# Block-diagonal queries of a self-attention stage: from GpSimd, tile by tile, to ScalarE, 512 tokens at a time

## The chip, the cores and the metric

One core of one Trainium2 chip. The metric is the device time of one launch in microseconds (us), the median over several executions.

## The reference, cut to what matters

One decoder layer on 2048 tokens (32 sequences of 64) of width 256, all in float32: self-attention, cross-attention, and a mixture of 64 experts with 6 chosen per token and a shared expert; each is followed by a residual sum and a layer norm. The change lies in the self-attention (16 heads of 16):

```python
q = split(hidden_states @ Wq.T + bq)
k = split(hidden_states @ Wk.T + bk)
v = split(hidden_states @ Wv.T + bv)
scores = jnp.einsum('bhsd,bhtd->bhst', q, k)
bias = alibi_slopes[:, None, None] * rel
scores = (scores + bias[None]) / math.sqrt(HD)
scores = 30.0 * jnp.tanh(scores / 30.0)
scores = jnp.where(causal[None, None], scores, -jnp.inf)
probs = jax.nn.softmax(scores, axis=-1)
ctx = jnp.einsum('bhst,bhtd->bhsd', probs, v)
...
x = _layernorm(x + ctx @ Wo.T + bo)
```

## The kernel before, in words

The five engines each run an instruction list of their own, written out by hand, and meet at semaphores. The work has three stages, one after the other: self-attention, cross-attention with routing and the shared expert beside it, and the routed experts with the final sum. The time line of the stages, in the profiled execution: self-attention to about 171 us, cross-attention to about 350 us, experts to the end.

A **tile** is 128 tokens, that is two sequences; there are 16. A **group** is 512 tokens, that is 4 tiles. Every query and key of one group comes as four "chunks" (two for queries, two for keys; a chunk holds 128 of the 256 features, on partitions, by 512 tokens). TensorE computes a chunk by `qk_chunk` (L689, two passes of a float32 product over the two halves of the width) and ScalarE takes it out of PSUM by `qk_in` (L513), adding the bias, into `qT` or `kT`, which lie in `reg_qk`. Values come a tile at a time: `v_tile` (L695), taken out by `v_in` (L520).

The scores of a tile (`scores_of`, L721) multiply the keys of 4 heads (64 partitions) with **block-diagonal queries** `qdiag`: for each of 4 heads `h` in such a group of partitions there is a copy of the queries in which all partitions that belong to other heads are zero. GpSimd makes these copies: `diagonals(j)` (L425) multiplies the 128 tokens of tile `j` in `qT` by the 0/1 column `head[:, h]`, once for each of the 4 values of `h`. Each covers both halves of the width (128 partitions x 256 elements). Three tiles of them (`QR = 3`) fit in `reg_q`; tile `j` takes the place of tile `j-3`.

Each engine runs through steps `i` = -3 to 16. What a step holds, in the order of each engine's list:

- **TensorE** (`self_step`): values with probabilities `pv(i)` (L732); one chunk of queries or keys of a later group (up to step 8); turn of the context `tr(i)` (L747); one `v_tile` (up to step 8); output projection `o(i)` (L764); scores of tile `i+2` (L721).
- **VectorE**: scores of `i+1` plus position bias into `prob` (L1054); softmax division of the context `i` (L1066, L1068); causal mask of `i+1` (L1074); layer norm result `x1(i-1)` (L1078); residual sum and statistics of `i` (L1084 to L1088). At steps 1, 5, 9 it adds a bias to the rows of the next group (L1047), and at step 14 it clears part of `reg_qk` for the cross-attention (L1093).
- **ScalarE**: tanh (L533) and exp (L536) of tile `i+1`; eviction of the turned context `i` (L541); eviction of the step's chunk (L513) and of its value tile (L520, two instructions).
- **GpSimd**: `norm(i)`, the Newton steps of the layer norm's inverse root (L102 to L106), then `diagonals(i+3)`; at steps 1, 3, 5, 7 a copy for the cross-attention's values (L438), at step 8 it clears part of `wring` (L461), upon which SyncE's queue may load the first tile of cross-attention keys (L340).

A chunk for group `n` and position `m` is made in step `4n - 7 + m`. Group 0 and its four value tiles are made before the steps begin, in eight different PSUM banks; from then on all chunks use bank 2.

The lines that matter in the loop, from GpSimd's list:

```python
for i in range(NT):
    norm(i)
    if i + QR < NT:
        diagonals(i + QR)
```

and from TensorE's `scores_of(j)`:

```python
pe.wait_ge(qd_in, QH * (j + 1))
pe.wait_ge(qk_ev, 4 * (j // GROUP) + 4)
wait(pe, biased, j)
```

Of the kernel before, what the change touches and what calls it, by code (L numbers as in the profile page):

```python
# [18 lines left out]
ALU = mybir.AluOpType  # L19
ACT = mybir.ActivationFunctionType  # L20
# [5 lines left out]
P = 128  # L26
D = 256
KC = D // P
B, S = 32, 64
T = B * S  # L30
NT = T // P
# [5 lines left out]
QH, XHT = RT // HD, RT // XD  # L37
# [17 lines left out]
GROUP = 4  # L55
N512 = 512


def wait(eng, sem, value):

    if isinstance(value, int) and value <= 0:
        return
    eng.wait_ge(sem, value)
# [45 lines left out]
def decoder(nc, x, xT, ctxT, ctx, wqT, wkT, wvT, woT, bq, bk, bv, bo, slopes, gwT, wgu, wdn, wsgu, wsda, wsdb, out):  # L109
    with ExitStack() as stack:  # L110
        def sb(name, shape, dt=F32):
            return stack.enter_context(nc.sbuf_tensor(name, shape, dt))

        def sem(name):
            return stack.enter_context(nc.semaphore(name))
# [6 lines left out]
        ps = stack.enter_context(nc.psum_tensor("ps", [P, 8, N512], F32))  # L122
# [12 lines left out]
        reg_qk = sb("reg_qk", [P, 2 * KC * T])  # L135
        qT = reg_qk[:, 0:KC * T].rearrange("p (c t) -> p c t", c=KC)
        kT = reg_qk[:, KC * T:].rearrange("p (c t) -> p c t", c=KC)
# [6 lines left out]
        NQ = 2 * KC * 8 * P  # L144
        QR = 3
        NQD = QR * KC * QH * P
        reg_q = sb("reg_q", [P, NQ + 2 * KC * P])
        qdiag = reg_q[:, 0:NQD].rearrange("p (r c h t) -> p r c h t", r=QR, c=KC, h=QH)
        at = [0]
# [26 lines left out]
        bv_sb, bo_sb = sb("bv_sb", [P, 2]), sb("bo_sb", [P, D])  # L176
        head, head2 = sb("head", [P, QH]), sb("head2", [P, 2 * QH])
        sl_sb = sb("sl_sb", [P, H])
# [58 lines left out]
        qk_mm, qk_ev, v_mm, v_ev = sem("qk_mm"), sem("qk_ev"), sem("v_mm"), sem("v_ev")  # L237
        qd_in, heads, bo_mm, zeros = sem("qd_in"), sem("heads"), sem("bo_mm"), sem("zeros")
        sc_mm, biased, tanhed, exped, masked = sem("sc_mm"), sem("biased"), sem("tanhed"), sem("exped"), sem("masked")
# [48 lines left out]
        def shared_at(i):  # L288

            n, f = divmod(i - GROUP - 2, GROUP)  # L290
            return (n, f) if 0 <= n < GM else (-1, -1)

        def there(i, shift=0):

            return not isinstance(i, int) or 0 <= i + shift < NT
# [3 lines left out]
        def _(sp):  # L299
            def columns_in(n):  # L300
                cols512 = slice(n * N512, (n + 1) * N512)
                sp.dma_start(xT_sb[:, :, cols512], xT[:, :, cols512]).then_inc(l_xT[n], 16)

            sp.dma_start(wq_sb[:], wqT).then_inc(l_wq, 16)
            columns_in(0)
            sp.dma_start(wk_sb[:], wkT).then_inc(l_wk, 16)
            sp.dma_start(bq_sb[:], bq).then_inc(l_bqk, 16)
# [85 lines left out]
        def _(pool):  # L393
# [24 lines left out]

            def diagonals(j):

                r = j % QR
                pool.wait_ge(qk_ev, 4 * (j // GROUP) + KC)
                wait(pool, sc_mm, j - QR + 1)
                for h in range(QH):
                    g.tensor_scalar(qdiag[:, r, :, h, :], qT[:, :, j * P:(j + 1) * P], head[:, h:h + 1], None,  # L425
                                    ALU.mult).then_inc(qd_in, 1)

            def norm(n):
# [15 lines left out]
            pool.wait_ge(c_pool, 6)  # L444
            pool.wait_ge(heads, 1)
            for j in range(QR):
                diagonals(j)

            for i in range(NT):
                norm(i)  # L450
                if i + QR < NT:
                    diagonals(i + QR)
                if i == 1:
                    pool.wait_ge(l_ctx, 32)
                if i % 2 and i < 8:
                    pool.wait_ge(qd_in, QH * (i + QR + 1))
                    context_values(i // 2)
                    pool.wait_ge(xinit, 2 + i // 2 + 1)
                if i == 8:
                    pool.wait_ge(xinit, 6)  # L460
                    g.memset(wring[:, 0:XK], 0.0).then_inc(xz[0], 1)  # L461
# [45 lines left out]
        def _(sc):  # L507
            a = nc.scalar
            def qk_in(n, m, bank):
                dst, b = ((qT, bq_sb), (kT, bk_sb))[m // KC]  # L510
                c = m % KC
                sc.wait_ge(qk_mm, 4 * n + m + 1)
                a.activation(dst[:, c, n * N512:(n + 1) * N512], ps[:, bank, :], ACT.Identity,  # L513
                             bias=b[:, c:c + 1]).then_inc(qk_ev, 1)

# [32 lines left out]
            sc.wait_ge(l_bqk, 32)  # L548
            for m in range(2 * KC):
                qk_in(0, m, m)  # L550
            sc.wait_ge(vinit, 3)
# [132 lines left out]
        def _(pe):  # L684
            mm = pe.matmul
            def qk_chunk(n, m, bank):
                w, c = (wq_sb, wk_sb)[m // KC], m % KC
                for k in range(KC):
                    last = mm(ps[:, bank, :], w[:, k, c * P:(c + 1) * P], xT_sb[:, k, n * N512:(n + 1) * N512],  # L689
                              start=(k == 0), stop=(k == KC - 1))  # L690
                last.then_inc(qk_mm, 1)
# [6 lines left out]

            pe.wait_ge(l_wq, 16)
            pe.wait_ge(l_xT[0], 16)  # L700
            for m in range(2 * KC):
                if m == KC:
                    pe.wait_ge(l_wk, 16)
                qk_chunk(0, m, m)
# [3 lines left out]
            pe.wait_ge(const, 3)  # L708
            pe.wait_ge(qk_ev, 4)

            def scores_of(j):
                q = j % QR
                pe.wait_ge(qd_in, QH * (j + 1))
                pe.wait_ge(qk_ev, 4 * (j // GROUP) + 4)
                wait(pe, biased, j)
                for c in range(KC):
                    for g in range(2):
                        half = slice(g * RT, (g + 1) * RT)
                        for b in range(2):
                            t = slice(b * S, (b + 1) * S)  # L720
                            last = mm(ps[t, g, c * QH * S:(c + 1) * QH * S], kT[half, c, j * P + b * S:j * P + (b + 1) * S],  # L721
                                      qdiag[half, q, c, :, t], start=True, stop=True)
                last.then_inc(sc_mm, 1)

            def self_step(i, r):
# [12 lines left out]
                if n < T // N512:  # L738
                    if m == 0:
                        pe.wait_ge(l_xT[n], 16)  # L740
                    pe.wait_ge(qk_ev, 4 * n + m)
                    qk_chunk(n, m, 2)
# [271 lines left out]
        def _(ve):  # L1014
# [9 lines left out]
            con.then(v.tensor_reduce(head2[:], ident[:].rearrange("p (g e) -> p g e", g=2 * QH), AX, ALU.add))  # L1024
            con.then(v.tensor_tensor(head[:], head2[:, 0:QH], head2[:, QH:2 * QH], ALU.add))
            ve.sem_inc(heads, 1)
            ve.wait_ge(iotas, 3)
            con.then(v.tensor_copy(rel[:], rel_i[:]))
# [20 lines left out]
            def self_step(i, r):  # L1049
# [41 lines left out]
                if i == NT - 2:  # L1091
                    ve.wait_ge(qd_in, QH * NT)
                    v.memset(reg_qk[:, 0:XK], 0.0).then_inc(xz[1], 1)  # L1093
# [310 lines left out]
```

## Time and profile before

| | |
|---|---|
| time, median of 3 runs | 815.96 us (810.26 to 819.54) |
| the profiled execution's own time | 814.35 us |
| its span, first to last instruction | 812.6 us |
| TensorE busy over the span | 715.8 us (88%) |
| VectorE busy | 508.8 us (63%) |
| ScalarE busy | 278.2 us (34%) |
| GpSimd busy | 453.6 us (56%) |
| mean granted TensorE clock | 0.914 of full speed |

Busy shares are means over three stages with different limits, so they don't say what limits the self-attention; its own rows do. Matmuls are pipelined: the start of one group of matmuls and the start of the next give the time that the group took, which is a little less than the duration shown beside it.

### The profile page before, as it was taken

To read this page: it belongs to the slowest core of one execution; us is meant where nothing else is said; L and a number is where in the kernel's file an instruction comes from. 1 tells how busy PE (TensorE), PEld (TensorE's weight loads), DVE (VectorE), ACT (ScalarE), POOL (GpSimd) and SP (SyncE) were. 2 spreads that over 40 slices of the span, in tenths; PEclk is the share of its full clock that TensorE was granted. 3 is DMA by queue.
4 is the path that set the end of the run, shared out by engine and by line. 5 is a ranking of instruction groups with operands and counts; after the bars stand their busy time and mean duration, and the time that the engine had idled before them with its cause. 6 is when DMAs were issued, how large, how long until landed. Compare 5 with 4: busy or idle time off the path is not lost.

```text
span 812.6 us, 17778 instructions
## 1 busy us (share of the span) xinstructions
PE 715.8 (88%) x4648; PEld 481.1 (59%) x4649; DVE 508.8 (63%) x1665; ACT 278.2 (34%) x569; POOL 453.6 (56%) x573
## 2 busy tenths in 40 slices
PE   6988767768989999988799999999999999997484
PEld 3555444435655665755566666666666666665373
DVE  6455554656987878865556666666666666664264
ACT  3544332314556576462022222222222222221012
POOL 7277888621477766677255556655566555563300
PEclk9978875558989999999999999999999999998798
DMA  8533023003245252252278888888888899884584
GB/s 232 148 111 109 21 92 118 0 14 125 75 160 188 96 192 71 83 184 90 83 168 208 187 212 211 214 211 210 208 205 201 207 205 207 204 187 74 129 258 157
DMA packets 96653, 123.04 MB, mean 151 GB/s; under 512 B 10976, under 2 KB 76736, under 8 KB 96448
## 3 DMA queue, kind: packets, MB, share of 16 engines
q0 software_dynamic: 23616, 30.69, 20.5%
q1 hardware_dynamic: 35488, 52.83, 19.4%
q10 hardware_dynamic: 37472, 38.59, 17.1%
q8 instruction: 37, 0.61, 0.3%
q14 instruction: 40, 0.33, 0.1%
HBM read 71.33 MB, written 50.73 MB: 150 GB/s over the span
## 4 chain that ended last, share of the span: by engine, by line
PE 71%; DVE 9%; POOL 7%; issue 6%; DMA 3%; ACT 2%; SPq 1%; DVEq 1%; POOLq 0%; ACTq 0%
PE ps L947 18%; PE ps L966 13%; PE ps L957 5%; PE ps L823 5%; POOL reg_q L425 4%; PE ps L689 4%; PE ps L937 3%; PE ps L792 3%; PE ps L812 3%; PE ps L832 3%; PE ps L801 3%; PE ps L1002 2%; PE ps L721 2%; DMA wring<-acc_d 2%; PE ps L732 2%
## 5 line engine op out<-in xcount | busy, mean ns | idle before, releaser
L492 POOL DMA_INDIRECT acc_d<-reg_q,toks x132 | 205.2, 1555 | 164.3 <-DVE reg_q L1295 129.9
L947 PE MATMUL ps<-wring,reg_q 128*128 x528 | 180.6, 465 | 1.0 <-DVE reg_q L1265 1.0
L966 PE MATMUL ps<-wring,reg_q 88*128 x528 | 137.4, 382 | 0.7 <-ACT reg_q L641 0.6
L966 PEld LDWEIGHTS ps<-wring,reg_q 88*128 88x128 f32 x528 | 100.1, 191 | 38.1 <-issue 5.8
L475 POOL DMA_INDIRECT rows_d<-x_sb,slot x96 | 93.7, 976 | 37.9 <-issue 26.2
L947 PEld LDWEIGHTS ps<-wring,reg_q 128*128 128x128 f32 x528 | 91.1, 193 | 29.8 <-issue 2.3
L641 ACT ACTIVATE reg_q<-ps 88x256 f32<-88x256 f32 x132 | 50.2, 380 | 136.3 <-PE ps L957 112.1
L645 ACT ACTIVATE reg_q<-ps 128x176 f32<-128x176 f32 x132 | 41.9, 318 | 139.1 <-PE ps L947 139.0
L1265 DVE COPY reg_q<-ps 128x256 f32<-128x256 f32 x132 | 56.1, 425 | 48.7 <-PE ps L937 44.4
L1295 DVE TENSOR_SCALAR reg_q<-ps,wcol 128x256 f32<-128x256 f32 x132 | 63.8, 484 | 33.4 <-PE ps L966 33.4
L1275 DVE TENSOR_TENSOR reg_q<-reg_q,ps 128x176 f32<-128x176 f32 x132 | 44.6, 338 | 49.9 <-ACT reg_q L645 49.7
L425 POOL TENSOR_SCALAR reg_q<-reg_qk,head 128x256 f32<-128x256 f32 x64 | 71.0, 1124 | 8.6 <-ACT reg_qk L513 5.1
L957 PE MATMUL ps<-ident,reg_q 128*88 128x128 f32 x264 | 56.0, 294 | 7.1 <-issue 4.4
L957 PEld LDWEIGHTS ps<-ident,reg_q 128*88 128x88 f32 x264 | 22.1, 124 | 49.6 <-DVE reg_q L1275 44.6
L937 PE MATMUL ps<-ident,reg_q 128*128 128x128 f32 x264 | 50.9, 275 | 0.0
L823 PE MATMUL ps<-reg_v,wsgu_sb 128*128 128x512 f32 (+1 forms) x96 | 46.4, 630 | 0.8 <-DVE off L1171 0.8
L102 POOL TENSOR_SCALAR ltmp<-lmv 128x1 f32<-128x1 f32 x32 | 6.0, 188 | 73.3 <-DVE lmv L1133 37.9
L812 PEld LDWEIGHTS ps<-xval,prob 128*64 128x64 f32 x1024 | 34.0, 143 | 18.9 <-ACT prob L569 15.7
L533 ACT ACTIVATE prob<-prob 128x1024 f32<-128x1024 f32 x16 | 16.9, 1057 | 74.3 <-DVE prob L1054 74.3
L721 PE MATMUL ps<-reg_q,reg_qk 64*64 64x256 f32 x256 | 24.4, 512 | 19.2 <-POOL reg_q L425 19.2
L563 ACT ACTIVATE reg_v<-reg_v 128x1024 f32<-128x1024 f32 x32 | 33.7, 1053 | 20.9 <-DVE reg_v L1106 20.7
L1104 DVE TENSOR_REDUCE xmax<-ps 128x16 f32<-128x1024 f32 x32 | 39.2, 1224 | 2.5 <-PE ps L792 2.2
(202 smaller groups left out, 1158.7 us busy)
## 6 DMA issues: line engine op xcount, KB each, us to landing
wring<-in_wgu SPq DMA_DIRECT2D x64, 352.0 KB
reg_q<-rows_d ACTq DMA_DIRECT2D x134, 136.0 KB, 3.1
wring<-in_wdn SPq DMA_DIRECT2D x64, 176.0 KB
rows_d<-pad ACTq DMA_DIRECT2D x4, 2176.0 KB, 8.1
acc_d<-pad ACTq DMA_DIRECT2D x4, 2176.0 KB
wring<-acc_d SPq DMA_DIRECT2D x16, 512.0 KB, 4.8
acc_d<-reg_q,toks POOLq DMA_INDIRECT x132, 4.6
xT_sb<-in_xT SPq DMA_DIRECT2D x4, 512.0 KB, 7.1
```

The source lines that it names most:

```text
L425: g.tensor_scalar(qdiag[:, r, :, h, :], qT[:, :, j * P:(j + 1) * P], head[:, h:h + 1], None, ALU.mult).then_inc(qd_in, 1)
L475: g.indirect_dma_start(out=rows_d[:, :], out_offset=bass.IndirectOffsetOnAxis(ap=slot[:, 8 * j + k:8 * j + k + 1], axis=0), in_=x_sb[:, j, ...
L492: g.indirect_dma_start(out=acc_d[:, :], out_offset=bass.IndirectOffsetOnAxis(ap=toks[:, q:q + 1], axis=0), in_=y_sb[:, q, :], in_offset=No ...
L641: a.activation(actT[0:FH, r, :], ps[0:FH, 4 + r, 0:2 * P], ACT.Copy).then_inc(b_actT, 1)
L812: last = mm(ps[b * S:(b + 1) * S, 6, (8 * c + n) * 18:(8 * c + n + 1) * 18], xpT[:, c, n * P + b * S:n * P + (b + 1) * S], xval[:, 2 * i + ...
L823: last = mm(ps[0:m, bank + u, :], wsgu_sb[:, k, u * SF + f0:u * SF + f0 + m], x2T[:, k, n * N512:(n + 1) * N512], start=(k == 0), stop=(k ...
L937: last = pe.transpose(ps[:, r, c * P:(c + 1) * P], xg[:, q, c * P:(c + 1) * P], ident[:])
L947: last = mm(ps[:, 2 + r, 0:2 * F], xgT[:, r, c * P:(c + 1) * P], wring[:, bass.ds(w_slot * W_SLOT + c * 2 * F, 2 * F)], start=(c == 0), st ...
L957: last = pe.transpose(ps[0:FH, 4 + r, c * P:(c + 1) * P], act[:, r, c * FH:(c + 1) * FH], ident[:])
L966: last = mm(ps[:, 6 + r, 0:D], actT[0:FH, r, c * P:(c + 1) * P], wring[0:FH, bass.ds(slots[0] * W_SLOT + WGU + c * D, D)], start=(c == 0), ...
L1265: v.tensor_copy(xgT[:, r, :], ps[:, r, 0:D]).then_inc(b_xgT, 1)
L1295: v.tensor_scalar(y_sb[:, q, :], ps[:, 6 + r, 0:D], wcol[:, r:r + 1], None, ALU.mult).then_inc(b_y, 1)
```

## The change

The first product to leave PSUM is now the block-diagonal one. For a query chunk ScalarE runs four activations (one for each `h`) over 512 tokens instead of one, each with a column `head[:, h]` as scale and `bqh[:, c, h]` (the bias times that column) as bias, straight into `qdiag`. `qT`, GpSimd's `diagonals` and the semaphore `qd_in` are gone. `qdiag` now has two buffers of a whole group each, one in `reg_qk` where `qT` was and one in `reg_q`. In each group the two key chunks come first, then the two query chunks. For group 0 VectorE evicts one of the two key chunks and one of the two query chunks (five instructions), so that the two engines share them. `wk` is loaded ahead of `wq`.

```diff
-        QR = 3
-        qdiag = reg_q[:, 0:NQD].rearrange("p (r c h t) -> p r c h t", r=QR, c=KC, h=QH)
+        qdiag = [a[:, 0:NQ].rearrange("p (c h t) -> p c h t", c=KC, h=QH) for a in (reg_qk, reg_q)]
...
+        def evicted(n, m):
+            return (1 + QH) * (2 * n - 1) + (0, 1, 2, 2 + QH, 2 + 2 * QH)[m]
...
+            sp.dma_start(wk_sb[:], wkT).then_inc(l_wk, 16)
+            columns_in(0)
             sp.dma_start(wq_sb[:], wqT).then_inc(l_wq, 16)
-            columns_in(0)
-            sp.dma_start(wk_sb[:], wkT).then_inc(l_wk, 16)
...
-            def diagonals(j):
-                r = j % QR
-                pool.wait_ge(qk_ev, 4 * (j // GROUP) + KC)
-                wait(pool, sc_mm, j - QR + 1)
-                for h in range(QH):
-                    g.tensor_scalar(qdiag[:, r, :, h, :], qT[:, :, j * P:(j + 1) * P], head[:, h:h + 1], None,
-                                    ALU.mult).then_inc(qd_in, 1)
...
-            pool.wait_ge(heads, 1)
-            for j in range(QR):
-                diagonals(j)
             for i in range(NT):
                 norm(i)
-                if i + QR < NT:
-                    diagonals(i + QR)
...
             def qk_in(n, m, bank):
-                dst, b = ((qT, bq_sb), (kT, bk_sb))[m // KC]
                 c = m % KC
                 sc.wait_ge(qk_mm, 4 * n + m + 1)
-                a.activation(dst[:, c, n * N512:(n + 1) * N512], ps[:, bank, :], ACT.Identity,
-                             bias=b[:, c:c + 1]).then_inc(qk_ev, 1)
+                if m < KC:
+                    a.activation(kT[:, c, n * N512:(n + 1) * N512], ps[:, bank, :], ACT.Identity,
+                                 bias=bk_sb[:, c:c + 1]).then_inc(qk_ev, 1)
+                    return
+                wait(sc, sc_mm, GROUP * (n - 1))
+                for h in range(QH):
+                    a.activation(qdiag[n % 2][:, c, h, :], ps[:, bank, :], ACT.Identity,
+                                 bias=bqh[:, c, h:h + 1], scale=head[:, h:h + 1]).then_inc(qk_ev, 1)
...
-            for m in range(2 * KC):
-                qk_in(0, m, m)
+            qk_in(0, 0, 0)
+            sc.wait_ge(heads, 1)
+            qk_in(0, KC, KC)
...
-                w, c = (wq_sb, wk_sb)[m // KC], m % KC
+                w, c = (wk_sb, wq_sb)[m // KC], m % KC
...
-            pe.wait_ge(qk_ev, 4)
+            pe.wait_ge(qk_ev, 1 + QH)
+            pe.wait_ge(qk_dve, 1 + QH)
             def scores_of(j):
-                q = j % QR
-                pe.wait_ge(qd_in, QH * (j + 1))
-                pe.wait_ge(qk_ev, 4 * (j // GROUP) + 4)
+                n, tok = j // GROUP, j % GROUP * P
+                pe.wait_ge(qk_ev, evicted(n, 4))
                 wait(pe, biased, j)
...
-                                      qdiag[half, q, c, :, t], start=True, stop=True)
+                                      qdiag[n % 2][half, c, :, tok + b * S:tok + (b + 1) * S], start=True, stop=True)
...
-                    pe.wait_ge(qk_ev, 4 * n + m)
+                    pe.wait_ge(qk_ev, evicted(n, m))
...
+            ve.wait_ge(l_bqk, 32)
+            con.then(v.tensor_tensor(bqh[:], bq_sb[:].unsqueeze(2).to_broadcast([P, KC, QH]),
+                                     head[:].unsqueeze(1).to_broadcast([P, KC, QH]), ALU.mult))
             ve.sem_inc(heads, 1)
+            ve.wait_ge(qk_mm, 2)
+            v.tensor_scalar(kT[:, 1, 0:N512], ps[:, 1, :], bk_sb[:, 1:2], None, ALU.add).then_inc(qk_dve, 1)
+            ve.wait_ge(qk_mm, 2 * KC)
+            for h in range(QH):
+                v.tensor_scalar(qdiag[0][:, 1, h, :], ps[:, 2 * KC - 1, :], head[:, h:h + 1], bqh[:, 1, h:h + 1],
+                                ALU.mult, ALU.add).then_inc(qk_dve, 1)
...
                 if i == NT - 2:
-                    ve.wait_ge(qd_in, QH * NT)
                     v.memset(reg_qk[:, 0:XK], 0.0).then_inc(xz[1], 1)
```

## Rows read from the trace of the kernel before

**Rows 1.** Waits of 38 to 160 us: who for whom, us in total, times, longest.
```profile
PE ps L721 <- POOL reg_q L425: 19.2, 7, 4.1
```
**Rows 2.** Page, GpSimd's copies: count, busy us, mean ns, idle before.
```profile
L425 POOL TENSOR_SCALAR reg_q<-reg_qk,head 128x256 f32<-128x256 f32 x64 | 71.0, 1124 | 8.6 <-ACT reg_qk L513 5.1
```
**Rows 3.** Chain that ended last, one round: start us, us, what.
```profile
57.32 0.44 DVE lstats L1086
...
61.30 4.66 POOL reg_q L425 x4
66.00 1.98 PE ps L721 x16
```
**Rows 4.** Timeline of TensorE, steps 1 to 3.
```profile
42.02 1.13 PE L764 MATMUL ps<-wo_sb,cbuf 128*128 128x256 f32 x4
46.59 1.99 PE L721 MATMUL ps<-reg_q,reg_qk 64*64 64x256 f32 x16 [3.44 <-POOL reg_q L425]
...
50.36 3.78 PE L689 MATMUL ps<-xT_sb,wq_sb 128*128 128x512 f32 x4
...
56.70 1.09 PE L721 MATMUL ps<-reg_q,reg_qk 64*64 64x256 f32 x16
...
61.73 1.13 PE L764 MATMUL ps<-wo_sb,cbuf 128*128 128x256 f32 x4
```
**Rows 5.** Timeline of VectorE and ScalarE, step 3.
```profile
57.88 1.21 DVE L1054 TENSOR_TENSOR prob<-ps,bias 128x1024 f32<-128x1024 f32 x1
...
59.12 1.06 ACT L533 ACTIVATE prob<-prob 128x1024 f32<-128x1024 f32 x1 [2.38 <-DVE prob L1054]
...
61.57 0.68 ACT L513 ACTIVATE reg_qk<-ps,bk_sb 128x512 f32<-128x512 f32 x1
62.14 0.79 ACT L520 ACTIVATE reg_v<-ps 64x256 f32<-64x256 f32 x2
...
63.90 0.18 DVE L1088 BATCH_NORM_AGGREGATE lmv<-lstats 128x2 f32<-128x6 f32 x1
```
**Rows 6.** Timeline of ScalarE near the end: evictions with two column operands.
```profile
784.54 0.56 ACT L669 ACTIVATE prob<-ps,fnm,frs 128x256 f32<-128x256 f32 x1
...
790.40 1.02 ACT L669 ACTIVATE prob<-ps,fnm,frs 128x256 f32<-128x256 f32 x2 [5.31 <-DVE fnm L1349]
```
**Rows 7.** Timeline of TensorE, steps 9 to 15 and the end.
```profile
117.58 2.08 PE L764 MATMUL ps<-wo_sb,cbuf 128*128 128x256 f32 x4 [1.52 <-ACT cbuf L541]
122.80 1.99 PE L721 MATMUL ps<-reg_q,reg_qk 64*64 64x256 f32 x16 [3.15 <-POOL reg_q L425]
...
132.16 1.99 PE L721 MATMUL ps<-reg_q,reg_qk 64*64 64x256 f32 x16 [1.46 <-POOL reg_q L425]
...
139.98 1.99 PE L721 MATMUL ps<-reg_q,reg_qk 64*64 64x256 f32 x16
...
156.52 1.70 PE L721 MATMUL ps<-reg_q,reg_qk 64*64 64x256 f32 x16
...
169.22 2.08 PE L764 MATMUL ps<-wo_sb,cbuf 128*128 128x256 f32 x4 [0.47 <-ACT cbuf L541]
```
**Rows 8.** Windows: length, busy us of PE, PEld, DVE, ACT, POOL; PEclk; DMA share; GB/s.
```profile
35.00:40.00 5.00, 5.00 (x61) 3.52 (x60) 4.02 (x7) 2.56 (x6) 1.30 (x5) 1.00 0.00 0
45.00:50.00 5.00, 3.42 (x44) 2.30 (x46) 1.97 (x2) 0.10 (x1) 3.93 (x10) 0.52 0.97 320
135.00:140.00 5.00, 3.71 (x29) 2.34 (x26) 2.82 (x5) 2.43 (x3) 4.39 (x5) 0.50 0.12 36
```
**Rows 9.** Timeline of the start, before the first scores.
```profile
13.97 0.69 ACT L513 ACTIVATE reg_qk<-ps,bk_sb 128x512 f32<-128x512 f32 x1 [1.03 <-PE ps L689]
...
15.48 3.62 PE L695 MATMUL ps<-wv_sb,xT_sb 128*128 128x256 f32 x16
...
16.61 3.33 ACT L520 ACTIVATE reg_v<-ps 64x256 f32<-64x256 f32 x8 [0.23 <-PE ps L695]
...
25.67 1.23 DVE L1054 TENSOR_TENSOR prob<-ps,bias 128x1024 f32<-128x1024 f32 x1 [9.11 <-PE ps L721]
```

More of the change, by code:

```diff
@@ L135, in decoder @@
         reg_qk = sb("reg_qk", [P, 2 * KC * T])
-        qT = reg_qk[:, 0:KC * T].rearrange("p (c t) -> p c t", c=KC)
         kT = reg_qk[:, KC * T:].rearrange("p (c t) -> p c t", c=KC)
@@ L144, in decoder @@
         NQ = 2 * KC * 8 * P
-        QR = 3
-        NQD = QR * KC * QH * P
         reg_q = sb("reg_q", [P, NQ + 2 * KC * P])
-        qdiag = reg_q[:, 0:NQD].rearrange("p (r c h t) -> p r c h t", r=QR, c=KC, h=QH)
+        qdiag = [a[:, 0:NQ].rearrange("p (c h t) -> p c h t", c=KC, h=QH) for a in (reg_qk, reg_q)]
         at = [0]
@@ L176, in decoder @@
         bv_sb, bo_sb = sb("bv_sb", [P, 2]), sb("bo_sb", [P, D])
-        head, head2 = sb("head", [P, QH]), sb("head2", [P, 2 * QH])
+        head, head2, bqh = sb("head", [P, QH]), sb("head2", [P, 2 * QH]), sb("bqh", [P, KC, QH])
         sl_sb = sb("sl_sb", [P, H])
@@ L237, in decoder @@
         qk_mm, qk_ev, v_mm, v_ev = sem("qk_mm"), sem("qk_ev"), sem("v_mm"), sem("v_ev")
-        qd_in, heads, bo_mm, zeros = sem("qd_in"), sem("heads"), sem("bo_mm"), sem("zeros")
+        qk_dve, heads, bo_mm, zeros = sem("qk_dve"), sem("heads"), sem("bo_mm"), sem("zeros")
         sc_mm, biased, tanhed, exped, masked = sem("sc_mm"), sem("biased"), sem("tanhed"), sem("exped"), sem("masked")
@@ L455, in _ @@
                 if i % 2 and i < 8:
-                    pool.wait_ge(qd_in, QH * (i + QR + 1))
                     context_values(i // 2)
@@ L697, in v_tile @@
                 last.then_inc(v_mm, 1)
-            pe.wait_ge(l_wq, 16)
+            pe.wait_ge(l_wk, 16)
             pe.wait_ge(l_xT[0], 16)
@@ L702, in _ @@
                 if m == KC:
-                    pe.wait_ge(l_wk, 16)
+                    pe.wait_ge(l_wq, 16)
                 qk_chunk(0, m, m)
```

## The prediction

> **What bounds the kernel now.** The stages differ, so I read them apart. The list of waits of the steady part of the self-attention (38 to 160 us) comes first: the scores' matmuls are the ones that wait for GpSimd's copies, 19.2 us in 7 stalls of up to 4.1 us [rows 1]. The chain of waits shows what the loop is: statistics of tile i on VectorE, eight small Newton steps on GpSimd (until 61.3), four copies (4.66 us), then scores (1.98) [rows 3], and on through the step. GpSimd's list is in order, so `diagonals(i+3)` stands behind `norm(i)`, and `norm(i)` behind the end of VectorE's step i. The timeline of TensorE gives the pace: scores of tile 3 start at 46.59, of tile 11 at 122.80 [rows 4, 7], that is 76.2 us for 8 tiles, 9.5 each. The windows show a second loss: TensorE has its full clock while it is fed (1.00 from 35 to 40 us) and half of it (0.52) just after a stall of 3.44 us, where the values and the query chunk run at 1.2 GHz (a chunk takes 3.78 us) [rows 4, 8]. After step 8 no chunks are left, and from 117.58 on the clock is 1.2 GHz nearly all the way: 0.50 at 135 to 140 us [rows 7, 8]. The later stages contain nothing that the change edits.
>
> **The copies leave GpSimd.** 64 instructions of 1.12 us mean go, 71.0 us of GpSimd [rows 2]. Worth on the path is only what the scores wait. Three pieces:
>
> (a) Scores of tile 3. The projection before them ends at 43.15, and they start at 46.59 after an idle 3.44 us behind the copies [rows 4]. Without copies they start at 43.15: 3.4 us gained. The mask of tile 2 is what the next values need; its bias add followed the scores of step 0, ahead of the stall, so it is ready by then.
>
> (b) Tiles 3 to 11, eight steps with chunks. What limits them once GpSimd doesn't? TensorE: in step 3, fed and at full clock, scores of tile 4 start at 56.70 and the projection of tile 3 starts at 61.73 and lasts 1.13 (a little less to the next group's start), so that the next scores could have begun at about 62.75: 6.05 us [rows 4]. VectorE: bias add at 57.88, last statistics end at 64.08 [rows 5]; this loop has bias, tanh, exp, mask, norm result, sum and statistics in series, so its step is 6.2 us. That is the longer one. GpSimd's `norm` is done 3.3 us after the statistics (61.3 against 58.0) [rows 3, 5], and its result is wanted only after the next mask, which waits for the exp (from tanh's 59.12, two of 1.06 and the mask of 1.2: 62.5), so it is covered by about 1 us; if that cover went, VectorE would wait. Steps 1 and 5 add the row bias on VectorE behind the statistics, 1.2 us each (it is as large as the bias add, 1.21 [rows 5]), and nothing hides it once VectorE is the limit: 2.3 us. Sum: 8 x 6.2 + 2.3 = 51.9 against 76.2, 24.3 us gained.
>
> (c) Tiles 11 to 15 and the end. TensorE has no chunks here. In the kernel before the clock had fallen by the projection of step 9 (2.08 us against 1.13 in step 3 [rows 4]) though the stall behind the copies came only after it [rows 7]: what stood ahead of it was a wait of 1.52 us for ScalarE, whose eviction stands behind the exp; with no chunk to fill it the softmax chain leaves that gap in each step. The change leaves those gaps, so I take 1.2 GHz there too. A step at that clock with no wait for copies stands in the trace: 132.16 to 139.98, 7.82 us [rows 7]. So 3 x 7.82 + 8.3 (step 9 with its row bias, partly hidden) = 31.8 against 33.7 (122.80 to 156.52): 1.9 gained. The projection and scores of step 9 at the low clock put tile 11 back by 1.0. The last two steps (to 171.3) keep their length.
>
> **What ScalarE takes on.** Each query chunk costs four activations of 512 columns with two column operands, in place of one with one (0.68 us [rows 5]). No row has that form. Between: 0.68 each (second operand free), and 0.78: the 256-column evictions with two column operands take 0.56, and two back to back 1.02 [rows 6], so another 256 columns at the pace of the 512-column one's growth (0.21) give 0.77 alone and 0.67 for each that follows. I take 0.77 + 3 x 0.67 = 2.8 us; the bounds for four are 2.7 and 3.1. In step 3 the chunk's eviction starts at 61.57; with 2.8 it ends at 64.4, the value tile's two (0.79) end at 65.1, and the next tanh is due at 59.12 + 6.2 = 65.3 [rows 5]. It fits by 0.2 us; at 3.1 it is 0.1 late in each of the 4 query steps after tile 3, 0.4 in all. Queued behind the four are the value eviction and then tanh, on which VectorE's mask waits; TensorE's next chunk wants bank 2 at 6.2 + 1.1 after the scores, a us after it is free. The wait for scores of group n-2 is past: chunk m = 2 of group n is evicted in step 4n-5, and scores 4n-5 were made in step 4n-7. Keys ahead of queries costs nothing: the first scores of a group come two steps after its last chunk. On-path cost: 0.
>
> The Trainium skill speaks against the place of this work: its page "ScalarE: Activation LUTs", section "Rules for kernel authors", has multiply and add go to VectorE rather than ScalarE. Here the rows say otherwise: ScalarE is idle 2.38 us ahead of a tanh in step 3 while VectorE is the loop [rows 5]; 2.8 us more on VectorE in the four query steps would by that rule cost some 11 us instead of saving any.
>
> **The start.** VectorE gets 5 evictions of 512 columns from PSUM. Its 1024-column bias add from PSUM takes 1.21 us [rows 5], so one lies between 0.6 and 1.2; I take 0.7, nearer to half, as such operations go by their columns. Four of them follow the last chunk, which is there when the value tiles begin (15.48): they end at 18.3, before TensorE is through with the value tiles (19.1), where it waits for them [rows 9]; at 1.2 they end at 20.3 and cost 1.2 us. The set-up operations and the first bias add are queued behind them; that bias add starts at 25.67 after 9.11 us idle [rows 9], more than the 3.5 us that come in: covered; with that cover gone each us would count. On ScalarE the query chunk is there at 13.97, as the third chunk was [rows 9]; four evictions end at 16.8, and the value evictions start there instead of at 16.61 [rows 9]. TensorE's fifth value tile waits for them. Price 0.3 us; bounds 0 and 1.5. The load of `wk` before `wq` swaps equal transfers: 0. VectorE's dropped wait at step 14 had long been met: 0. SyncE's first key tile for the cross-attention is released by GpSimd's clearing at step 8, which comes earlier and was early anyway; the second key tile is still released by VectorE's clearing at step 14, so the cross-attention's start keeps its distance. The padding writes of ScalarE's queue at steps 1, 4, 7, 10 move closer together; one is 16 x 128 rows of 272 floats, 2.2 MB, some 7 us at the 320 GB/s of the window in which one runs [rows 8], and three steps of 6.2 us lie between two; nobody waits for them in this stage. 0, with up to 1 against.
>
> **Sum.** 3.4 + 24.3 - 1.0 + 1.9 - 0.3 = 28.3 us. Against the profiled execution's own 814.35 (its span 812.6 and 1.75 around it; 1.6 below the median of the runs shown): 786.0 us.
>
> **Rivals.** (1) TensorE stays warm to the end of the stage. Then steps 9 on take 6.2 us in place of 7.8, and the last two lose their slow projections: the stage ends some 9 us earlier, 777 us. For it: the stalls of 3 us that preceded most falls are gone. Against: by 117.58 it had fallen with no stall behind copies in that step, after a gap of 1.5 us, and 0.50 was held while TensorE was busy 3.71 of 5 us [rows 7, 8]. Something between (a warm spell as the one that shortened the scores at 156.52 to 1.70 [rows 7]) gives 783.
> (2) ScalarE becomes the bound in query steps. It decides from 3.0 us per chunk on. If an activation with a scale column takes as long as half the 1024-column tanh plus its fixed part again, 1.0 each, a chunk takes 4.0 us, 1.0 more than the step has room for, and six such steps (the two ahead of tile 3 too) eat 6 us: 792. With contention on top, up to 796.
> (3) The slower end: TensorE at 1.2 GHz for the whole stage. A chunk step is then the sum of its groups at that clock: values 1.9, chunk 3.7, turn 0.7, value tile 2.0, projection 2.0, scores 1.9, less overlaps, 11.8 us; 8 of them are 94.4 plus nothing for VectorE, against 76.2. With (a) and (c) that leaves 13 us lost: 827 us. It decides once over 58% of the steps are slow ((9.5 - 6.2) / (11.8 - 6.2)). For it: half the time before is at that clock. Against: from 35 to 40 us, fed without a stall, the clock is 1.00, and after the stall the scores are back from 1.99 to 1.09 us by 56.70 [rows 4]. By the Trainium skill's page "TensorE: Matmul & The Clock Gate" ("What's actually happening") the throttled clock is the default and activity releases it, which the two windows bear out so far: 1.00 while it is fed, 0.52 after the stall [rows 8].
> (4) It does less than it says: some wait that I don't see (the group's buffer, bank 2) takes the place of the copies, in each tile. If the pace stays near 9 us, the gain is 4 to 7 us: 809.
>
> **Chances.** Forecast (with its share of small sizes) 0.66, warm to the end 0.15, ScalarE's bound 0.10, same pace 0.05, slower 0.04. The range 775 to 796 takes in the forecast, (1), (2) and the scatter of the runs; what lies outside is 0.12 or so. A measurement of this kernel tells about 1% from no change: faster by over 1% 0.91, within 1% 0.05, slower by over 1% 0.04.
>
> **What would show it.** In the profile after: no L425 group; scores starting every 6.2 us from tile 3 to 11 with PEclk 1.00; VectorE's bias add with no idle time ahead of it, or idle only for its own scores; four activations of 2.8 us in a query step; 7.8 us steps at 0.50 after step 9; the last projection ending near 143 us instead of 171; the later stages as long as before. The prediction is wrong if the clock doesn't hold in the chunk steps, if ScalarE's queue is seen behind the scores, or if the cross-attention starts with a longer wait for its keys.

## The result, and the profile after

The changed kernel takes 784.24 us (median of 4 runs, 778.54 to 787.94), against 815.3 us for the kernel before (4 runs, 810.26 to 819.54): a ratio of 0.9615, 95% interval 0.9535 to 0.9696. The prediction was 786.0 us, inside its range of 775 to 796. The execution profiled took 784.77 us, its span 783.0; before, 814.35 and 812.6.

GpSimd's busy time in the page of the kernel after (busy us, share of the span, instructions) fell from 453.6 to 385.8 us, by nearly what the copies took [rows 2], and ScalarE's rose by 12 us:

```profile
PE 700.4 (89%) x4648; PEld 470.4 (60%) x4649; DVE 510.9 (65%) x1671; ACT 290.5 (37%) x588; POOL 385.8 (49%) x509
```

The waits of 38 to 143 us in the kernel after (who for whom, us in total, times, longest) no longer hold the scores behind GpSimd [rows 1]; the longest that remain on VectorE and TensorE are those of the softmax chain, and GpSimd is the engine that waits most:

```profile
POOL ltmp L102 <- DVE lmv L1090: 47.0, 14, 4.9
ACT prob L523 <- DVE prob L1056: 40.9, 14, 5.4
DVE prob L1076 <- ACT prob L526: 20.9, 14, 1.6
...
PE ps L755 <- ACT cbuf L531: 10.0, 12, 1.5
```

TensorE's timeline of the kernel after, the scores (L712) of tiles 3, 4, 5, 6, 11, 12, 15 and the projections (L755) of steps 9 and 15. They answer to rows 4 and 7:

```profile
42.01 1.09 PE L712 MATMUL ps<-reg_qk 64*64 64x256 f32 x16
...
49.22 1.09 PE L712 MATMUL ps<-reg_q,reg_qk 64*64 64x256 f32 x16
...
55.75 1.09 PE L712 MATMUL ps<-reg_q,reg_qk 64*64 64x256 f32 x16
...
61.84 1.09 PE L712 MATMUL ps<-reg_q,reg_qk 64*64 64x256 f32 x16
...
94.30 1.90 PE L755 MATMUL ps<-wo_sb,cbuf 128*128 128x256 f32 x4 [1.52 <-ACT cbuf L531]
96.13 1.95 PE L712 MATMUL ps<-reg_qk 64*64 64x256 f32 x16
...
104.15 1.99 PE L712 MATMUL ps<-reg_q,reg_qk 64*64 64x256 f32 x16
...
126.72 1.99 PE L712 MATMUL ps<-reg_q,reg_qk 64*64 64x256 f32 x16
...
139.70 2.07 PE L755 MATMUL ps<-wo_sb,cbuf 128*128 128x256 f32 x4 [0.47 <-ACT cbuf L531]
```

Tile 3 starts at 42.0 instead of 46.6. From tile 3 to tile 11 it takes 54.1 us instead of 76.2, from tile 11 to 15 30.6 instead of 33.7. The last projection ends at 141.8 instead of 171.3, 29.5 us earlier, and that is the whole difference of the spans (29.6): what follows takes 641.2 us in one profile and 641.3 in the other.

Windows of the kernel after (length, then busy us of PE, PEld, DVE, ACT, POOL; granted clock; DMA share; GB/s), the eight steps with chunks and the rest of the stage:

```profile
40.00:90.00 50.00, 47.17 (x476) 28.80 (x475) 37.05 (x62) 35.84 (x58) 22.68 (x61) 1.00 0.41 135
90.00:140.00 50.00, 34.26 (x335) 21.08 (x332) 31.10 (x55) 15.56 (x22) 18.06 (x57) 0.68 0.15 49
```

While there are chunks, TensorE is busy 94% of the time and keeps 2.4 GHz throughout, where it fell to 0.52 after a stall before [rows 8]. Without chunks it is at 1.2 GHz for most of the time, with spells at full clock.

### The profile page after: what moved, and what is told of

Same layout as the page of the kernel before. It is cut to its first block, busy times and chain, and to the rows that moved or that the text cites. A ratio compares the mean times of both kernels' runs of the same rounds, so it can differ in the third digit from the quotient of the medians.

```text
span 783.0 us, 17730 instructions
## 1 busy us (share of the span) xinstructions
PE 700.4 (89%) x4648; PEld 470.4 (60%) x4649; DVE 510.9 (65%) x1671; ACT 290.5 (37%) x588; POOL 385.8 (49%) x509
## 4 chain that ended last, share of the span: by engine, by line
PE 71%; DVE 11%; issue 6%; ACT 4%; DMA 3%; SPq 3%; DVEq 1%; POOL 0%; ACTq 0%; POOLq 0%
PE ps L938 19%; PE ps L957 14%; PE ps L948 5%; PE ps L814 4%; PE ps L928 3%; PE ps L783 3%; PE ps L823 3%; PE ps L803 3%; SPq L341 3%; PE ps L680 3%; PE ps L792 2%; PE ps L755 2%; PE ps L993 2%; DMA wring<-acc_d 2%; DVE prob L1056 2%
## 5 line engine op out<-in xcount | busy, mean ns | idle before, releaser
L102 POOL TENSOR_SCALAR ltmp<-lmv 128x1 f32<-128x1 f32 x32 | 8.7, 271 | 119.2 <-DVE lmv L1090 80.6
L948 PEld LDWEIGHTS ps<-ident,reg_q 128*88 128x88 f32 x264 | 22.1, 123 | 49.7 <-DVE reg_q L1276 44.5
L814 PE MATMUL ps<-reg_v,wsgu_sb 128*128 128x512 f32 (+1 forms) x96 | 46.6, 632 | 0.8 <-DVE off L1172 0.8
L554 ACT ACTIVATE reg_v<-reg_v 128x1024 f32<-128x1024 f32 x32 | 33.7, 1053 | 20.6 <-DVE reg_v L1107 20.4
L1107 DVE TENSOR_TENSOR reg_v<-ps,xmax 128x1024 f32<-128x1024 f32 x32 | 39.2, 1224 | 1.1
L803 PE MATMUL ps<-xval,prob 128*64 128x18 f32 x1024 | 37.2, 216 | 2.4 <-ACT prob L560 2.2
L993 PE MATMUL ps<-wring,ident 128*128 128x256 f32 x96 | 25.4, 403 | 14.2 <-DVE wring L1323 14.2
```

The source lines that it names most:

```text
L803: last = mm(ps[b * S:(b + 1) * S, 6, (8 * c + n) * 18:(8 * c + n + 1) * 18], xpT[:, c, n * P + b * S:n * P + (b + 1) * S], xval[:, 2 * i + ...
L814: last = mm(ps[0:m, bank + u, :], wsgu_sb[:, k, u * SF + f0:u * SF + f0 + m], x2T[:, k, n * N512:(n + 1) * N512], start=(k == 0), stop=(k ...
L948: last = pe.transpose(ps[0:FH, 4 + r, c * P:(c + 1) * P], act[:, r, c * FH:(c + 1) * FH], ident[:])
```

## The experiments

The total of a run tells about 1% apart. Part of that comes from the later stages: in the profiles of this study, what follows the last projection took 633 to 641 us. So I read each edit of the self-attention by the end of its last projection ("stage end", from one profile each) as well. The runs came in groups, each with the kernel before beside it; the table has its times in each group.

| kernel | group | stage end, us | time, us (runs) |
|---|---|---|---|
| before | 1; 2; 3; 4 | 171.3 (group 1) | 815.3 (4); 811.6 (7); 815.2 (7); 813.2 (11) |
| changed | 1; 3; 4 | 141.8; 142.7; 142.6 | 784.2 (4); 778.7 (4); 781.4 (6) |
| copies ahead of the norm | 2 | 157.5 | 800.8 (4) |
| ring of four | 2 | 159.0 | 800.3 (1) |
| VectorE evicts the queries | 2 | 153.6 | 795.5 (1) |
| each query activation twice | 2 | 160.8 | 803.2 (1) |
| a fifth activation | 4 | 145.3 | 782.3 (1) |
| filled, double size | 3 | 149.3 | 784.6 (4) |
| row bias on GpSimd | 3 | 136.6 | 781.9 (4) |
| filled, double size, row bias on GpSimd | 3 | 146.8 | 786.1 (4) |
| filled to measure | 4 | 134.6 | 773.7 (6) |
| filled to measure, row bias on GpSimd | 4 | 131.8 | 773.4 (7) |

The first scores start anywhere from 23.3 to 25.3 us, whatever the edit. Counted from there the stage takes 146.9 us before and 118.4, 117.5 and 117.9 in the three profiles of the changed kernel, so that differences of stage ends carry up to 2 us of the start's scatter.

**How much of the gain was the copies' place, how much their amount.** The kernel before, with the two swapped:

```diff
             for i in range(NT):
-                norm(i)
                 if i + QR < NT:
                     diagonals(i + QR)
+                norm(i)
```

> The kernel before, with GpSimd making the copies of tile i+3 ahead of the norm of tile i instead of behind it; nothing is removed. Theory (copies late by their place): the copies of tile i+3 need only old scores, so they can run while VectorE works, and the scores of tiles 3 to 11 start every 7.5 to 8.0 us (GpSimd's own 3.0 + 4.3 us and the context copies) instead of 9.5; the stage ends 12 to 15 us earlier, near 801. Rival (GpSimd's amount of work is the bound already): pace and time unchanged within 3 us. Second rival (the low clock is the loss, and comes whatever the order): pace over 9 us with windows at 0.5.

Measured: ratio 0.9879 (0.9826 to 0.9933), stage end 157.5, 13.8 us earlier than before; the total fell by some 10 us. The pace from tile 3 to 11 is 8.3 us, a little over what I expected:

```profile
42.88 1.09 PE L721 MATMUL ps<-reg_q,reg_qk 64*64 64x256 f32 x16
...
109.58 1.99 PE L721 MATMUL ps<-reg_q,reg_qk 64*64 64x256 f32 x16
```

The scores wait for no copies any more; the wait has moved to VectorE's norm result, which now stands behind them. From its waits of 38 to 160 us:

```profile
DVE x_sb L1078 <- POOLq L432: 18.7, 13, 2.8
```

and GpSimd has hardly any idle time (window 40 to 100 us, columns as above):

```profile
40.00:100.00 60.00, 51.22 (x446) 30.45 (x445) 36.44 (x59) 28.69 (x48) 52.58 (x87) 0.91 0.33 109
```

52.6 of 60 us busy. So there were two losses: the loop through norm and copies, 13.8 us, and behind it GpSimd's amount of work, 15.7 us more, which taking the copies away recovered. The pace of 8.3 us with a clock of 0.91 over these steps speaks against the second rival, which wanted over 9 us.

**A deeper ring in the kernel before**, `QR = 4` for `QR = 3`.

> The kernel before with four tiles of copies in the ring instead of three; same instructions in the same order. Theory (the loop norm to copies to scores spans two tiles and takes 19 us): with a third tile in the loop it takes 19 us for three, so GpSimd's 8 us of work per tile becomes the pace; stage end 10 to 14 us earlier. Rival (amount of work): unchanged.

Measured once: stage end 159.0, 12.3 us earlier, pace 8.3 us. It is the same first loss, removed in another way, and it stops near the same second one: of 40 to 100 us GpSimd is busy 52.5. The rival that the amount of work was the bound already falls. Both edits together were not tried.

**Who should evict.** In the changed kernel, groups 1 to 3:

```diff
-                wait(sc, sc_mm, GROUP * (n - 1))
+                if n:
+                    return
...
+                n, m = divmod(i + 3 + GROUP, GROUP)
+                if n < T // N512 and m >= KC:
+                    ve.wait_ge(qk_mm, 4 * n + m + 1)
+                    wait(ve, sc_mm, GROUP * (n - 1))
+                    for h in range(QH):
+                        v.tensor_scalar(qdiag[n % 2][:, m - KC, h, :], ps[:, 2, :], head[:, h:h + 1],
+                                        bqh[:, m - KC, h:h + 1], ALU.mult, ALU.add).then_inc(qk_dve, 1)
                 if there(i, 1):
```

> The changed kernel, with the four block-diagonal evictions of groups 1 to 3 on VectorE (between the context division and the mask) instead of ScalarE. Theory (VectorE is the loop, ScalarE has room): the 4 x 0.72 us start when the chunk is there and put the mask back by some 2.3 us in six query steps: stage end 10 to 15 us later than in the changed kernel (141.8), 795 to 800 in all. Rival (such work belongs to VectorE, which idles 1.6 us ahead of each mask): within 2 us of the changed kernel.

Measured: stage end 153.6, 11 to 12 us later than the changed kernel's. The timeline of its VectorE shows why: three of the four evictions, then the mask that the next values wait for, without a gap between them; the mask of the next step, which is no query step, has its usual 1.59 us of idle time ahead of it:

```profile
68.83 2.24 DVE L1084 TENSOR_SCALAR reg_qk<-ps,head,bqh 128x512 f32<-128x512 f32 x3
70.98 1.22 DVE L1090 TENSOR_TENSOR prob<-prob,mask 128x1024 f32<-128x1024 f32 x1
...
77.00 1.22 DVE L1090 TENSOR_TENSOR prob<-prob,mask 128x1024 f32<-128x1024 f32 x1 [1.59 <-ACT prob L530]
```

The six query steps don't share this cost evenly. Against the changed kernel, tiles 3 to 11, with four of them, took 4.7 us more (58.8 against 54.1). The two early ones took 7.5 us more: tile 2 came 13.5 us after tile 1 instead of 7.9, and tile 3 8.0 after tile 2 instead of 6.1. In the first of these TensorE waited 4.75 us for the mask that stood behind four evictions. Behind that wait its matmuls ran slow (the next chunk took 3.78 us instead of 1.99), and VectorE's next four evictions, with a mask behind them again, waited for that slow chunk:

```profile
33.94 1.93 PE L729 MATMUL ps<-reg_v,prob 128*64 128x34 f32 x32 [4.75 <-DVE prob L1090]
35.80 3.78 PE L684 MATMUL ps<-xT_sb,wq_sb 128*128 128x512 f32 x4
...
39.62 2.96 DVE L1084 TENSOR_SCALAR reg_q<-ps,head,bqh 128x512 f32<-128x512 f32 x4 [2.99 <-PE ps L684]
```

So the stage end lies in the expected range, but the theory of 2.3 us in each of six steps missed how it comes about.

**ScalarE's room.** Each query activation of groups 1 to 3 twice, the first into spare memory; and, in a second kernel (with `if n and h == 0`), only a fifth one per chunk.

```diff
                 for h in range(QH):
+                    if n:
+                        a.activation(wring[:, 2048 + h * N512:2048 + (h + 1) * N512], ps[:, bank, :], ACT.Identity,
+                                     bias=bqh[:, c, h:h + 1], scale=head[:, h:h + 1])
                     a.activation(qdiag[n % 2][:, c, h, :], ps[:, bank, :], ACT.Identity,
                                  bias=bqh[:, c, h:h + 1], scale=head[:, h:h + 1]).then_inc(qk_ev, 1)
```

> The changed kernel with each query activation of groups 1 to 3 done twice (the first into spare memory): 5.5 us per query chunk instead of 2.8. Theory (room for 3.0 us in a query step): each of six query steps grows by about 2.4 us, stage end some 12 to 15 us later than 141.8. Rival (ScalarE has much more room, as it idles 3 us ahead of a tanh in key steps): under 6 us later.

> The changed kernel with a fifth activation (into spare memory) for each query chunk of groups 1 to 3: 3.5 us instead of 2.8. Theory (room for 3.0 us in a step of 6.2, beyond which each us counts): some 0.4 us more in the second and later query steps, stage end 1 to 3 us later than 141.8 to 142.8. Rival (the doubled run's 18 us came from 2.8 us more in each of six steps, with no room at all): 0.7 x 6 = 4 us or more later.

Measured: doubled, stage end 160.8, 18 to 19 us later; I had expected 12 to 15. With a fifth one, 145.3, some 3 us later. Timelines of ScalarE in step 3, the first of group 2's two query steps: first the changed kernel (four activations, eviction of values, tanh, with the wait ahead of tanh), then the one with a fifth:

```profile
54.53 2.78 ACT L503 ACTIVATE reg_qk<-ps,bqh,head 128x512 f32<-128x512 f32 x4
57.18 0.80 ACT L510 ACTIVATE reg_v<-ps 64x256 f32<-64x256 f32 x2
58.17 1.06 ACT L523 ACTIVATE prob<-prob 128x1024 f32<-128x1024 f32 x1 [0.19 <-DVE prob L1056]
```

```profile
56.66 0.77 ACT L504 ACTIVATE reg_q<-ps,bqh,head 128x512 f32<-128x512 f32 x1
57.32 2.79 ACT L506 ACTIVATE reg_qk<-ps,bqh,head 128x512 f32<-128x512 f32 x4
59.97 0.80 ACT L513 ACTIVATE reg_v<-ps 64x256 f32<-64x256 f32 x2
60.80 1.06 ACT L526 ACTIVATE prob<-prob 128x1024 f32<-128x1024 f32 x1
```

The fifth takes 0.66 us more, and the step from tile 5 to 6 grows from 6.09 to 6.58 (57.88 to 64.46), so that 0.17 of it is hidden and the rest counts: tanh, which waited 0.19 us in the changed kernel, follows the value eviction without a wait. That is the margin of 0.2 us in the prediction. It is the tightest step: in step 4 the changed kernel's tanh waits 0.88 us, and there the fifth activation costs nothing. In all, three of the six steps grew, by 0.4 to 0.5 us each, 1.4 us together; the rest of the 3 us lies in the start and in the steps without chunks, where the edit does nothing. The rival that there is no room at all wanted 4 us or more and six longer steps. In the doubled one the chunk took 5.5 us, 2.7 more; its four query steps between tiles 3 and 11 grew by 2.5, 3.1, 3.8 and 1.8 us, 0.4 more on average than expected, and the two early ones by 3.2 and 3.4; the start put the stage off by 1.4 more. Its timeline also has a wait of 3.90 us ahead of one projection, behind which the clock is low; how much of the surplus that is was not separated. The rival of much room falls.

**What holds the steps without chunks.** In the changed kernel, steps 9 to 15 get matmuls that nobody reads, where the chunk and the value tile would be. The diff is the first, double size; the one to measure has `range(KC)` in both places:

```diff
                     qk_chunk(n, m, 2)
+                elif there(i):
...
+                    for k in range(2 * KC):
+                        mm(ps[:, 2, :], wk_sb[:, k % KC, 0:P], xT_sb[:, k % KC, 0:N512], start=True, stop=True)
...
                     v_tile(j, 3)
+                elif there(i):
+                    for k in range(2 * KC):
+                        mm(ps[:, 3, 0:D], xT_sb[:, k % KC, 0:P], wv_sb[:, k % KC, :], start=True, stop=True)
```

> The changed kernel with eight matmuls whose results nobody reads in each of the steps 9 to 15, where the chunk and the value tile stand in earlier steps (four of 512 and four of 256 columns, into two unused banks). Theory (TensorE's clock falls in these steps for want of work, and a step at full clock is bound by VectorE's 6.2 us): clock 1.00, scores of tiles 11 to 15 at 6.2 us (7.4 after step 9) instead of 7.65, stage end 6 to 9 us earlier than in the changed kernel's 141.8, so near 777. Rival (the clock falls whatever fills the gaps): the fill takes 5.3 us a step at 0.5 and hides only 1.3, stage end over 15 us later.

Measured: ratio 0.9636 (0.9571 to 0.97), no gain, stage end 149.3. Both theories missed. The clock did as mine said, but the step was 8.52 us: I had written twice the matmuls of a chunk step. Its window and its fill in the timeline (x8 where a chunk is x4: one float32 matmul stands as two):

```profile
95.00:145.00 50.00, 50.00 (x405) 31.95 (x404) 27.07 (x47) 13.56 (x17) 15.50 (x49) 1.00 0.15 49
```

```profile
101.23 3.70 PE L739 MATMUL ps<-xT_sb,wk_sb 128*128 128x512 f32 x8
```

> The filled kernel with half the fill: two matmuls of 512 and two of 256 columns a step, which is what a chunk and a value tile are (each float32 matmul stands as two in the trace, so the first fill was twice a chunk step's). Theory (clock falls for want of work, and the first fill kept it at 1.00 but was itself the pace, 8.52 us a step): clock 1.00 and 6.2 us a step (7.3 after step 9), stage end 7 to 9 us earlier than the changed kernel's 141.8 to 142.8. Rival (the clock needs the larger fill): it falls as before, stage end later than 142.

Measured with half of it: ratio to the kernel before 0.9552 (0.95 to 0.9603), stage end 134.6. Its window and a step:

```profile
95.00:135.00 40.00, 37.45 (x365) 23.31 (x363) 28.53 (x51) 13.26 (x19) 16.16 (x50) 1.00 0.19 62
```

```profile
104.22 1.09 PE L712 MATMUL ps<-reg_q,reg_qk 64*64 64x256 f32 x16
...
110.25 1.09 PE L712 MATMUL ps<-reg_q,reg_qk 64*64 64x256 f32 x16
```

A step takes 6.0 us where the changed kernel takes 7.65 on average, although TensorE has more to do; between the two lines it has no wait left, so its own list is now the pace. Tiles 11 to 15 pass in 25.4 us instead of 30.5, and the end comes 8.0 us earlier than in the changed kernel of the same group of runs. So the low clock in these steps was a matter of work, and it was the bound. In the total the ratio's interval still touches that of the changed kernel in the same group (from 0.9591), so the 8 us rest on the profiles.

**The row bias.** In the changed kernel, the additions for groups 1 to 3 go from VectorE's steps 1, 5, 9 to GpSimd, ahead of its first norm:

```diff
...
             for i in range(NT):
+                if i == 0:
+                    pool.wait_ge(relc, 2)
+                    for n in range(1, 4):
+                        with_bias(n)
                 norm(i)
...
-                if i in (1, 5, 9):
-                    with_bias(i // GROUP + 1)
```

> The changed kernel with the row bias of groups 1 to 3 added by GpSimd ahead of its first norm instead of by VectorE at steps 1, 5 and 9. Theory (VectorE's list is the pace of the chunk steps): each of these steps loses its 1.2 us, stage end 2.5 to 3.5 us earlier than 141.8; GpSimd's three additions of about 2.2 us end before its first norm is due near 37, or put it off by little. Rival (the additions are hidden on VectorE too, or GpSimd's take so long that norm and mask are late): stage end within 1 us of 141.8, or later.

Measured: ratio 0.9617 (0.955 to 0.9685), which the scatter doesn't tell from the changed kernel; stage end 136.6, 5 to 6 us earlier, more than the 2.5 to 3.5 expected. Against the changed kernel of the same group, tiles 3 to 11 took 52.2 us instead of 53.5, and 11 to 15 27.2 instead of 30.7; 1.3 us of the 6 is an earlier start. Only the first of the steps from 11 to 15 had a row bias to lose; most of the gain there is more time at full clock (a mean of 0.75 over these tiles against 0.67), and why the clock stayed up longer is not shown. The three additions took 8.86 us on GpSimd, not 6.6, and put the first norm off by 2 us.

> Both of the last two edits together. Theory (two separate causes, clock and VectorE's list): the gains add, stage end 9 to 12 us earlier than 141.8, near 774 in all. Rival (with the row bias gone TensorE becomes the pace at 6.05 us and the fill stands in the way): no better than the filled one alone.

Measured: ratio 0.9642 (0.9567 to 0.9717), stage end 146.8: the double fill was the pace, and the row bias could gain only where there were chunks. With the fill to measure:

> The measured fill together with the row bias on GpSimd (alone it ended the stage at 136.6). Theory (two separate causes): the gains add; with clock 1.00 and no row bias each step from tile 3 to 15 is 6.1 to 6.4 us, stage end near 130, 11 to 13 us earlier than the changed kernel. In the total, whose later stages differ by some 8 us from run to run, about 770. Rival: the two gains are one (VectorE's list), stage end near 135.

Measured: stage end 131.8, 10.8 us earlier than the changed kernel in the same group; the gains add in part (8.0 and 6.2 alone, each in its group). Ratio to the kernel before 0.9547 (0.9505 to 0.9589), 773.4 us. In the same group of runs the changed kernel has 0.9646 (0.9591 to 0.9702): the intervals don't overlap, though 1.0% between them is less than the 1.2 to 1.6 expected. The rival that the two gains are one wanted a stage end near 135. The kernel with both edits is the fastest in the profile and beats both kernels; in time it is level with the filled one alone.

The changed kernel itself, run beside them twice:

> The changed kernel itself, beside the three above on the same chip: 0.96 of the kernel before, its stage ending near 142 us; what the three gain is read against this one. If the runs scatter by more than 1%, the stage ends in the profiles decide.

> The changed kernel beside the three above: 0.955 to 0.965 of the kernel before, stage end 141.5 to 143. The filled one with the row bias moved should lie 1.2 to 1.6% below it if the gain reaches the end.

Measured: 0.958 (0.9499 to 0.966) with stage end 142.7, and 0.9646 (0.9591 to 0.9702) with 142.6. The start scatters too: tile 3 at 43.9 and 43.3 instead of 42.0.

## Why the prediction was right, point by point

**The bound** was named rightly: scores behind copies behind norm. The swapped order and the ring of four, both without removing one copy, took 13.8 and 12.3 us of the 29.5, and the scores' wait for copies was gone. What the prediction did not say is that a second bound, GpSimd's 8 us of work per tile, lay close under the first.

**(a)** 3.4 us forecast for tile 3; 4.6 in the profile, of which 1.1 comes from the first scores (23.4 instead of 24.4). That 1.1 is luck of the start: in the two repeats tile 3 started at 43.9 and 43.3. Counted from the first scores, tile 3 comes after 18.65 us in all three profiles and after 22.16 before, 3.5 us less, as forecast.

**(b)** 51.9 us forecast for tiles 3 to 11, 54.1 measured. Two steps took 6.09 us and the two with a row bias 7.21, as the 6.05 to 6.2 and 1.2 said. Two things were not in the 51.9. The last of the eight steps took 7.62, for the projection was at the low clock already; that stood in (c) as 1.0. And the three that follow GpSimd's copies of the context for the next stage took 6.5 to 6.8: VectorE's mask or norm result is held up meanwhile. The fourth copy falls into the last step, where the mask took 2.05 us instead of 1.23; filled to measure, at full clock, that step still took 6.87. From VectorE's timeline, the norm result in step 3 and in step 4:

```profile
55.40 0.41 DVE L1080 TENSOR_SCALAR x_sb<-res,lmv,lrs 128x256 f32<-128x256 f32 x1
...
61.49 1.16 DVE L1080 TENSOR_SCALAR x_sb<-res,lmv,lrs 128x256 f32<-128x256 f32 x1
```

and GpSimd's copy beside the second:

```profile
60.56 1.94 POOL L430 COPY xval<-wring 64x1024 f32<-64x1024 f32 x1 [0.56 <-POOL lrs L106]
```

The shortest of these copies takes 1.06. This is the term that was mis-sized, by 1.2 us after the 1.0 of (c): "8 x 6.2" was read from a step (step 3 before) whose copy fell beside nothing of VectorE's.

**(c)** 31.8 us forecast for tiles 11 to 15, 30.6 measured; the clock fell in step 9 as forecast, with the same 1.52 us wait for ScalarE ahead of it, and came back for spells, which made the difference. Rival (1) did not happen by itself; the fill made it happen and gave 8.0 us, against the 9 that the prediction had worked out for it.

**ScalarE.** 2.8 us per query chunk forecast. Its timeline in step 0 of the changed kernel:

```profile
34.58 2.78 ACT L503 ACTIVATE reg_q<-ps,bqh,head 128x512 f32<-128x512 f32 x4
```

Its on-path cost was forecast as 0, with 0.2 us of margin; the fifth activation bears both out. The Trainium skill's rule that multiply and add go to VectorE ("ScalarE: Activation LUTs", "Rules for kernel authors") would have cost 11 to 12 us here; the page gives its reason for bf16, and all of this is float32. The 11 that the prediction gave it agrees by luck: it had 2.8 us in each of the four query steps after tile 3, which cost 4.7 us in all, and left out the two before it, which cost 7.5. Nor is VectorE faster at it: the four that it evicts at the start take 2.97 us, ScalarE's four 2.79:

```profile
12.92 2.79 ACT L503 ACTIVATE reg_qk<-ps,bqh,head 128x512 f32<-128x512 f32 x4 [1.46 <-PE ps L680]
14.38 3.62 PE L686 MATMUL ps<-wv_sb,xT_sb 128*128 128x256 f32 x16
14.58 2.97 DVE L1026 TENSOR_SCALAR reg_qk<-ps,head,bqh 128x512 f32<-128x512 f32 x4 [1.76 <-PE ps L680]
...
24.59 1.23 DVE L1056 TENSOR_TENSOR prob<-ps,bias 128x1024 f32<-128x1024 f32 x1 [3.77 <-PE ps L712]
```

**The start.** The same fence shows it: VectorE's evictions end at 17.55, before the value tiles' 18.0, and of its 9.11 us of idle time ahead of the first bias add [rows 9] 3.77 are left. The 0.3 us can't be seen in a start that scatters by 2 us between runs. Whether the order of keys and queries, or VectorE's share at the start, is worth anything was not tried by itself.

**The slower rival (3)** is refuted by the clock of 1.00 from 40 to 90 us. What the Trainium skill says ("TensorE: Matmul & The Clock Gate", "What's actually happening"), that the throttled clock is the default and activity releases it, fits both halves of this stage, and the filled kernels most clearly. Rival (4) is refuted by the waits: nothing took the copies' place.

The sum came out at 28.3 against 29.5 us. Start and (a) gave 1.5 more than forecast (4.6 against 3.1), (b) with the 1.0 of step 9 1.2 less (22.1 against 23.3), (c) 1.2 more (3.1 against 1.9), and the last two steps took 0.3 more than before: errors as large as the total's own partly cancel, and 1.1 of the 1.5 is the start's scatter.

## What to carry to other kernels

When a slow engine's list holds both a link of the main loop and bulk work behind it, look first at the order and at the depth of the buffer: here they give half the gain for nothing, and the other half needs the bulk work elsewhere. Move it to the engine with idle time inside the loop, counting that room in a step of the new pace (here 3.0 us for 2.8), not to the engine that is the loop. And where a stage runs at TensorE's low clock with gaps between its matmuls, size a fill from the steps that keep the clock: too large a one becomes the pace itself.

## What the runs showed of the hardware that was not expected

VectorE and GpSimd hold each other up. In the kernel after, GpSimd's first Newton step of step 1 takes 1.07 us, while VectorE adds the row bias from two operands in SBUF; the next one is short:

```profile
43.37 1.07 POOL L102 TENSOR_SCALAR ltmp<-lmv 128x1 f32<-128x1 f32 x1 [3.15 <-DVE lmv L1090]
44.52 0.19 POOL L103 TENSOR_SCALAR lrs<-ltmp 128x1 int32<-128x1 int32 x1
```

It ends with VectorE's (43.19 to 44.38). The same instruction takes 0.19 us in other steps, and 1.07 again in steps 5 and 9, which have a row bias too. In the kernel with the row bias moved to GpSimd it takes 0.19 in step 1 as well:

```profile
45.06 0.19 POOL L102 TENSOR_SCALAR ltmp<-lmv 128x1 f32<-128x1 f32 x1 [1.73 <-DVE lmv L1100]
```

The Trainium skill's "GPSIMD Engine Reference", "Specifications", has GpSimd share its SBUF interfaces with VectorE, with contention when VectorE reads two SBUF inputs; these rows agree, and the 0.9 us is close to the whole rest of VectorE's operation. In the other direction a norm result of 0.41 us took 1.16, as shown above.
